# Loading TensorE's expert addresses four at a time, and moving a batch's first transposition ahead of the load

### What is the reference?

```python
h2 = _rmsnorm(x, ffn_norm_w).reshape(Bx * Tx, Dx)
glogits = h2 @ gate_w + gate_b
topv, topi = jax.lax.top_k(glogits, TOPK)          # 32 experts, TOPK = 4
gw = jax.nn.softmax(topv, axis=-1)
combine = jnp.zeros((N, E), x.dtype).at[jnp.arange(N)[:, None], topi].add(gw)
...
    ug = h2 @ wu
    u, g = (ug[:, :DFF], ug[:, DFF:])              # DFF = 128
    return (acc + ce[:, None] * (jax.nn.silu(g) * u @ wd), None)
```

### What does the change do?

`where_loaded` takes a group instead of a batch and loads the group's four offsets (three in the last group). It is called ahead of the up products of each of the 16 groups, so 2 loads become 16. At batch 1's start the first transposition of sorted rows comes before the load; before, it came after it. At batch 0's start the load stays first, with 4 registers in place of 31.

```diff
--- before.py
+++ after.py
@@ -1201,9 +1201,10 @@
 
             IN_RANGE = "VectorE counts 0 or more experts and takes min(count, E1 - 1) * PACK1"
 
-            def where_loaded(b):
+            def where_loaded(G):
+                b, p0 = G // NG1, G % NG1 * GROUP1
                 pe.wait_ge(e_r, CONST1 + STEPS1 * b + IDS1)
-                return nc.values_load_multi_w_load_instructions(where1[b][:, 0:NOVER1], engines=(mybir.EngineType.PE,),
+                where[G % NG1] = nc.values_load_multi_w_load_instructions(where1[b][:, p0:min(p0 + GROUP1, NOVER1)], engines=(mybir.EngineType.PE,),
                                                                 min_val=0, max_val=(E1 - 1) * PACK1,
                                                                 skip_runtime_bounds_check_because=IN_RANGE)[1]
 
@@ -1267,12 +1268,12 @@
 
             def up_weights(p, h):
                 if h == 0 and p < NOVER1:
-                    return WALL[:, bass.ds(where[p], F1x2)]
+                    return WALL[:, bass.ds(where[p // GROUP1][p % GROUP1], F1x2)]
                 return WALL[:, p * PACK1:p * PACK1 + F1x2]
 
             def down_weights(p, h):
                 if h == 0 and p < NOVER1:
-                    return WALL[:, bass.ds(where[p] + F1x2, D)]
+                    return WALL[:, bass.ds(where[p // GROUP1][p % GROUP1] + F1x2, D)]
                 return WALL[:, p * PACK1 + F1x2:(p + 1) * PACK1]
 
             def up1(G, halves=range(2)):
@@ -1310,7 +1311,8 @@
                                        HT[:, G % 2, h0:h0 + HALF], down_weights(p, h), start=True, stop=True)
                 mm.then_inc(e_dn, 1)
 
-            where = where_loaded(0)
+            where = {}
+            where_loaded(0)
             pe.wait_ge(d_t, 2 * (3 * NG - 1) + 1)
             tokens_transposed(1, bank[0])
             blocks_transposed1(0)
@@ -1320,9 +1322,11 @@
             up1(0)
             blocks_transposed1(1)
             ranks(1)
+            where_loaded(1)
             up1(1)
             blocks_transposed1(2)
             hidden_transposed(0)
+            where_loaded(2)
             up1(2)
             blocks_transposed1(3)
             down1(0)
@@ -1330,12 +1334,13 @@
             for b in range(NB):
                 G0 = NG1 * b
                 if b:
-                    where = where_loaded(b)
                     blocks_transposed1(G0)
+                    where_loaded(G0)
                     up1(G0)
                     blocks_transposed1(G0 + 1)
                 for g in range(0 if b else 2, NG1):
                     if g + 1 < NG1:
+                        where_loaded(G0 + g + 1)
                         up1(G0 + g + 1)
                     if g + 2 < NG1:
                         blocks_transposed1(G0 + g + 2)
```

### Where does the old version spend its time?

The page is one execution under the profiler, slowest core; times in us unless marked ns, Lnnn a source line. Parts: engine busy times, 40 slices in busy tenths (PEclk is TensorE's granted clock), DMA queues, the critical chain, the costliest instruction groups (busy, mean ns, idle before and its releaser), DMA issues.

```text
span 478.7 us, 8280 instructions
## 1 busy us (share of the span) xinstructions
PE 357.8 (75%) x2689; PEld 312.1 (65%) x2689; DVE 299.7 (63%) x972; ACT 212.9 (44%) x593; POOL 209.5 (44%) x216
## 2 busy tenths in 40 slices
PE   2940598668989756898988999697997995899200
PEld 2840498537988646798878989697994664466100
DVE  4462121549857599979977897899845653134522
ACT  2210164024534215648674867665764452254200
POOL 4025867460000347636544463624761470660372
PEclk9965599959979877889998999986898999699855
DMA  3971356484000022332537127120715137131321
GB/s 98 343 246 34 96 170 211 140 290 129 0 1 1 0 61 62 78 73 51 154 78 226 45 63 188 31 58 2 230 51 177 51 117 267 47 95 70 101 60 33
DMA packets 30434, 50.62 MB, mean 106 GB/s; under 512 B 6756, under 2 KB 19423, under 8 KB 30313
## 3 DMA queue, kind: packets, MB, share of 16 engines
q1 hardware_dynamic: 23668, 36.09, 25.6%
q0 software_dynamic: 3888, 9.59, 6.6%
q10 hardware_dynamic: 2837, 4.42, 2.5%
HBM read 33.81 MB, written 13.55 MB: 99 GB/s over the span
## 4 chain that ended last, share of the span: by engine, by line
PE 50%; DVE 19%; issue 11%; POOL 8%; DMA 6%; ACT 3%; SPq 1%; POOLq 0%; ACTq 0%; DVEq 0%
PE top L1150 7%; PE mid L1289 6%; PE top L1309 3%; PE bank L1033 3%; PE mid L1123 2%; PE top L1198 2%; PE mid L1124 2%; PE bank L1137 2%; PE mid L957 2%; PE bank L1217 2%; PE top L1298 2%; PE top L966 2%; POOL W2L L841 1%; DVE BIG L1826 1%; PE bank L1189 1%
## 5 line engine op out<-in xcount | busy, mean ns | idle before, releaser
L797 POOL TENSOR_TENSOR BIG<-BIG 128x512 f32<-128x512 f32 x21 | 26.8, 1274 | 40.5 <-DVE BIG L1826 38.4
L832 POOL DMA_INDIRECT xs_dram<-XR,slot x32 | 32.2, 1007 | 20.8 <-DVE slot L1933 10.8
L1289 PE MATMUL mid<-BIG,VBD 128*64 (+1 forms) x256 | 36.1, 429 | 3.4 <-ACT VBD L1491 3.0
L1518 ACT ACTIVATE XNS<-XNS,nm 128x256 f32<-128x256 f32 x64 | 32.1, 506 | 11.0 <-DVE nm L1971 10.9
L1518 ACT ACTIVATE YT<-YT,nm 128x128 f32<-128x128 f32 (+1 forms) x64 | 28.6, 449 | 17.8 <-DVE nm L1971 17.8
L1124 PE MATMUL mid<-HL,HH 128*128 128x256 f32 (+1 forms) x128 | 36.1, 302 | 0.0
L688 POOL TENSOR_SCALAR ve<-mv 128x4 f32<-128x4 f32 x8 | 1.8, 230 | 77.1 <-DVE mv L1589 77.1
L802 POOL TENSOR_TENSOR W2H<-BIG,HH 128x512 fp32r<-128x512 f32 x16 | 20.4, 1275 | 31.6 <-ACT HH L1454 31.6
L1150 PE MATMUL top<-BIG,PTC 128*128 128x64 f32 x224 | 31.0, 282 | 3.8 <-ACT PTC L1502 3.6
L1150 PEld LDWEIGHTS top<-BIG,PTC 128*128 128x128 f32 x224 | 29.4, 203 | 5.8 <-ACT PTC L1502 5.4
L1150 PE MATMUL top<-VBD,PTC 128*128 128x64 f32 x224 | 30.9, 282 | 1.1 <-ACT PTC L1502 1.0
(11 more groups left out here) (358 smaller groups left out, 1068.9 us busy)
## 6 DMA issues: line engine op xcount, KB each, us to landing
ys_dram<-W ACTq DMA_DIRECT2D x16, 256.0 KB, 2.1
BIG<-in_L_ffn_packed_dram SPq DMA_DIRECT2D x5, 578.0 KB, 9.3
VTH<-HH SPq DMA_DIRECT2D x16, 128.0 KB, 2.3
VTH<-W2H SPq DMA_DIRECT2D x16, 128.0 KB, 2.4
VTL<-HH SPq DMA_DIRECT2D x16, 128.0 KB, 2.3
VTL<-W2H SPq DMA_DIRECT2D x16, 128.0 KB, 2.4
BIG<-in_L_ffn_packed_dram SPq DMA_DIRECT2D x5, 384.0 KB, 4.1
BIG<-in_L_ffn_packed_dram SPq DMA_DIRECT2D x1, 1728.0 KB, 8.0
```

The lines of the kernel that those rows point to most:

```text
L797: pool.tensor_tensor(TS[:, r % 2], T1[:, r % 2], T2[:, r % 2], ALU.add).then_inc(d_ts, 1)
L832: pool.indirect_dma_start(xs1_dram[b], bass.IndirectOffsetOnAxis(ap=slot1[:, u, k:k + 1], axis=0), XR[:, u, :], None, bounds_check=SLOTS1 ...
L1289: mm = pe.matmul(bank[2 + n % 3][h * HALF:(h + 1) * HALF, j * F1x2:(j + 1) * F1x2], XST[G % 3][:, x0:x0 + HALF], up_weights(p, h), start=T ...
L1518: ins = act.activation(pr, pr, ACT.Exp, bias=nm[:, n % 2, i, hd:hd + 1], scale=DH ** -0.5, accum_out=lD[:, n % 2, i, hd:hd + 1])
```

### How long did it take before?

| what | value |
|---|---|
| time, median of 3 runs (lowest to highest) | 478.01 us (476.27 to 479.18) |
| profiled execution's own time | 480.53 us |
| its span | 478.7 us |
| mean granted TensorE clock | 0.864 |
| TensorE matmul busy | 357.8 us (75%) |
| VectorE / ScalarE / GpSimd busy | 299.7 / 212.9 / 209.5 us |
| share of the chain that ended last, TensorE / VectorE | 50% / 19% |
| SyncE issues batch 1's first load of sorted rows (L658) | 397.4 us |
| these loads (2 of 512.0 KB), median from issue to landing | 4.5 us |
| last down matmuls begin | 445.24 us |
| GpSimd's last gathers on the chain | from 449.86 us |

### Did it help?

New time over old: 0.9866, so faster.

| kernel | median us | lowest to highest us | runs |
|---|---|---|---|
| before | 476.27 | 475.19 to 479.18 | 5 |
| changed | 471.14 | 469.2 to 476.38 | 5 |

The ratio is 0.9866, with a 95% interval of 0.9826 to 0.9906: 1.3% faster. On a median of 476.27 us the ratio is worth 6.4 us. The changed kernel's profiled execution, at 476.38 us, is the slowest of its five and counts as disturbed: the medians in the table include it and differ by 5.1 us, the ratio leaves it out.

A forecast was written before the change was run, and what follows sets the result against it. It took TensorE as the bound in the middle groups and the register load between the batches. From 478.0 us, minus 3.0 of wait and 3.3 of clock, plus 1 for loads: 472.7, with clock doubt 473.0 us, range 468.5 to 481.0.

The forecast's parts named there:

- The wait: At the join of the batches, the 2.98 us that the second register load left the matmul engine idle is removed.
- The clock: Batch 1's first two up groups no longer run at half clock: 3.3 us more goes, held likelier than not.
- The price of 14 more loads: Ten of the added loads stand in gapless stretches at 0.1 us each, 1 us; one load lasts about 0.9 us.
- Hiding under queued matmuls: In gapless stretches most of a load hides under matmuls already queued, 0.8 us by the old second load.
- Batch 0's start: At batch 0's start nothing is won, because VectorE's routing of batch 1 sets the end there.
- The order: At batch 1's start the transposition starts at about 402.9 us and the four-register load runs under ScalarE's copy.
- The other side: Ten gapless loads, mostly fixed latency of 2 us, show 12 us: about 484 us; slower by over 1% had chance 0.16.

### Why was the prediction right, and where its terms were off?

The main cause of the gain is the length of the register load at the join of the two batches. One load of 31 registers took 3.64 us there, held back all that stood behind it in TensorE's program and left the engine idle for 2.98 us. The load of four that stands there now takes 0.33 us and vanishes under the matmuls ahead of it. From batch 0's last 16 down matmuls to batch 1's last 16 it was 43.52 us before and 36.98 us after: 6.54 us, beside a measured ratio of 0.9866, or 6.4 us. With the loads split and the old order kept at the join, that stretch took the same 36.98 us and the kernel 470.81 us beside 477.18 for the one before.

- **The wait.** The prediction took 2.98 us of idle time as removed. The way from the down matmuls to the first up matmuls went from 5.74 to 3.00 us, so 2.74 us went. The transposition did win its 2.98 us, and 0.2 us more because it ran at the full clock; but ScalarE then had the previous copy (0.59 us) and its store's issue (0.33 us) ahead of the transposed rows, and TensorE waited 1.32 us for it instead of 0.86. The forecast had not asked what ScalarE was doing at the earlier time.
- **The clock.** Before, the granted clock was down to 0.50 after the idle time. The prediction credited two slow groups of up matmuls, 3.3 us. In the changed kernel's trace the clock stays at 1.00 from 396 to 440 us, and 6.54 - 2.74 = 3.80 us came from it, 0.5 us more than credited: the transposition between the two groups had been slow too (1.06 against 0.60 us), which the sum left out. The reason given for a clock that stays up, that only gaps under 1 us remain, was not met: 1.32 us remained at the join. The clock stayed up after it in all four traces that have that gap, so this step came true with some luck. That an idle time without a long register load can bring the fall was shown by making TensorE wait for a later load of rows, with the registers split: 2.51 us idle, then 16 up matmuls in 3.47 us, and the kernel took 476.92 us beside 477.19, no gain left. That trace accounts for 2.13 us of wait and 1.52 us of slow matmuls; where the rest of the gain went is open. The Trainium skill, "TensorE: Matmul & The Clock Gate", section "What's actually happening", says that the engine's default state is throttled and that activity releases it; by that rule, an idle time can be paid twice, and the traces at the join agree, with 2.74 us of wait and 3.80 us of slow matmuls here.
- **The price of 14 more loads.** This is the term that was mis-sized. The prediction estimated 0.9 us for a load of four and 1 us for ten of them. Most loads of four registers take 0.33 us, loads of 16 took 1.18 and 1.30 us: 0.07 to 0.08 us per register with hardly a fixed part. The lower bound in the prediction, 4/31 of the long load or 0.36 us, was near. It is no plain price per register, though: the load of three that ends each batch takes 0.77 to 0.83 us. All of these are short enough to hide. In the gapless stretch from 380 to 396 us TensorE is busy for all 16.00 us with loads in it, and the up matmuls after the 0.83 us load at 395.9 us follow without a gap, so they cost nothing. The Trainium skill, "DMA: Bandwidth & Descriptors", section "Latency and other measured facts", states a floor of about 600 ns for a `tensor_load`; most loads of four here, at 327 to 344 ns, lie below it, and the measurement decides.
- **Hiding under queued matmuls.** The prediction read 0.8 us of queued work from the start of the long load. With 16 and 15 registers at a time, loads of 1.64 and 1.57 us in the gapless stretches left 0.51 and 0.42 us idle: about 1.1 us is hidden. The step held, and its number was on the careful side.
- **Batch 0's start.** The prediction expected nothing won there, as VectorE's routing of batch 1 sets the end. From the attention's last out-projection to batch 0's last down matmuls it was 41.73 us before and 41.64 with the loads split. The trace of the changed kernel has 42.33, because the clock fell there in that execution after a wait of 2.17 us; in two other kernels with the same batch 0 it did not fall after the same wait.
- **The order.** The prediction let the gain begin with the earlier transposition. With the long load kept and the transposition alone moved ahead of it, that stretch, from batch 0's last 16 down matmuls to batch 1's last 16, took 39.60 us: 3.92 of the 6.54 us in the trace. The kernel took 474.98 us beside 477.18, a ratio of 0.9954 (0.9908 to 1.0001), so the times show 2.2 us, not clear of noise. With short loads the order is worth 0.00 us. Of the two parts of the change, the split is enough by itself.
- **The other side.** The way to about 484 us needed loads that are mostly fixed latency, of 2 us. Most loads of four took 0.33 us, and the longest load of the changed kernel, one of three registers, took 0.83 us and left nothing idle; that rules it out.

The forecast gain was 3.0 + 3.3 - 1 us, and the traces have 2.74 + 3.80 - 0.00. The first term was 0.2 us too high, the second 0.5 us too low and the cost 1 us too high. The forecast of 473.0 us lies 1.9 us above the measured 471.14, but most of that is not in the terms: it starts from the median of three runs of the kernel before, 478.0 us, and over five runs that median is 476.27 us, 1.7 us lower.

### What carries over to other kernels?

A load of many registers from SBUF is long and blocks the queue behind it: load few at a time, where matmuls are queued ahead, and it is free up to the queued work (about 1.1 us here). Price an idle time on TensorE by the matmuls that follow it as well as by its own length, since the clock may fall. Before you credit the end of a wait in full, look at what the next engine in the chain is doing at the earlier time.

### What did the runs show of the hardware?

- The fall of the clock is not fixed by the idle time just ahead of it. After 2.17 us without work in batch 0's start it fell in one trace (16 up matmuls in 3.33 us) and not in three others with the same wait. In the three traces where batch 0 starts with a load of 31 registers, it fell in each, after 1.83 to 1.87 us idle and a further 0.43 us (16 up matmuls in 3.17 to 3.38 us). At the join it fell after 2.98, 2.31 and 2.51 us, and stayed after 1.32 us in all four traces that have that.
- It stayed down for different lengths: for two groups of up matmuls after 2.98 us idle (3.80 us lost), for one after 2.31 us (1.6 us lost) and 2.51 us (1.5 us lost).
- Fewer registers can take longer. Loads of 3 took 0.77 to 0.83 us in each of the four traces that have them, and nearly all loads of 4 took 0.33 to 0.40 us; loads of 15 took 1.57 and 1.64 us, loads of 16 took 1.18 and 1.30 us. Each of the longer ones is also the last load of its batch, so no run tells whether the count or the place makes the difference.
- Loads of the same size differ: 31 registers took 2.80 to 2.81 us at batch 0's start, but 3.33 and 3.64 us at the join. At the join the DMA engines were busy for nearly all of the time (share 0.98 to 1.03 from 402 to 406 us before), but they were busy in batch 0's start as well (0.88), and in the changed kernel the load of 4 at the join took 0.33 us at a share of 1.03. So no run here tells what made the long ones longer.
